# Moving the down path's inner products to GpSimd, respacing the contraction sums, and reordering dense work in a fused transformer block

## The diff under test

- The six products of the down path's inner weights go from VectorE, ahead of the first rope, to GpSimd, where they wait for the first 12 row maxima. Their last part lies in other memory, and ScalarE's wait for them stands before its first write of gelu input instead of before the contraction products.
- The sum of the output biases goes from VectorE to GpSimd.
- In the front, the cast of q's heads goes to ScalarE, and both tails follow on VectorE.
- The front's eight A units stand ahead of the transposes of the folded up weights; before, six did.
- The 24 contraction mixes are spread over steps 2 to 17 by the table `CON` (before: two in each of steps 2 to 13), with three buffers for products where there were four, and each `fold_down` waits for its share of the sums.
- GpSimd's gelu tails wait for both casts of heads (before: for the first).
- Places in the batch: down 0 from step 24 to 25, VectorE's second gelu tails from 27 to 29, x loads from 25 to 26 and from 21 to 23, and GpSimd's order.

```diff
@@ -69,16 +69,16 @@
     7: [("qk", 0)], 8: [("qk", 1)], 9: [("up", 1)], 10: [("qk", 2)], 11: [("qk", 3)], 12: [("up", 2)],
     13: [("maxT", 2)], 14: [("up", 3)], 15: [("out", 0), ("con", 0)], 16: [("out", 1), ("con", 1)],
     17: [("con", 2)], 18: [("up", 4)], 19: [("con", 3)], 20: [("up", 5)], 21: [("maxT", 3)], 22: [("up", 6)],
-    23: [("up", 7)], 24: [("down", 0)], 26: [("down", 1)], 28: [("maxT", 4)], 30: [("down", 2)],
+    23: [("up", 7)], 25: [("down", 0)], 26: [("down", 1)], 28: [("maxT", 4)], 30: [("down", 2)],
     31: [("down", 3)]
 }
 
 
 PLACE = {
-    "leave": 1, "invert": 1, "x_in": 25, "stats": 1, "norm": 3, "rope": (8, 12),
-    "turn": (10, 14), "gelu": (15, 25), "heads": (15, 26), "tails": (19, 27), "out_turn": (22, 6), "store": 18, "x_again": 21
+    "leave": 1, "invert": 1, "x_in": 26, "stats": 1, "norm": 3, "rope": (8, 12),
+    "turn": (10, 14), "gelu": (15, 25), "heads": (15, 26), "tails": (19, 29), "out_turn": (22, 6), "store": 18, "x_again": 23
 }
-POOL_ORDER = ("norm3", "guess", "rope0", "rope1", "hidden0", "norm0", "norm1", "residual", "hidden1", "norm2")
+POOL_ORDER = ("norm3", "guess", "rope0", "norm0", "rope1", "hidden0", "norm1", "residual", "norm2", "hidden1")
 PE_ORDER = (("A", "B", "D"), ("A", "B", "V", "D"))
 BANK = {}
 FRONT = ("xT", "qk")
@@ -86,8 +86,10 @@
 LN_OPS, ROPE_DVE, ROPE_POOL = 17, 8, 4
 HEAD, AGAIN, TAIL = (0, 0), (1, 2), (2, 1)
 STACK_DMAS = GROUP
-CON_FIRST = 2
+CON = (0, 0, 1, 0, 1, 2, 1, 2, 1, 2, 1, 1, 2, 2, 2, 2, 2, 2)
 AHEAD = 14
+CAST_AT = 6
+SUMS_DONE = (2 * 4 * OUTER - AHEAD + 1) // 2 + 1
 SHIFT_DMAS = 4
 
 
...
@@ -204,7 +206,7 @@
 
         fold_a = cut(0, HC * (EMB + 1)).rearrange("p (k e) -> p k e", k=HC)
 
-        path = [[path_t[:, 0:PATH_LAST], path_t[:, PATH_LAST:PATH]], [cut(24 * KB, PATH_LAST), cut(32 * KB, PATH - PATH_LAST)]]
+        path = [[path_t[:, 0:PATH_LAST], path_t[:, PATH_LAST:PATH]], [cut(24 * KB, PATH_LAST), mix_down[:, 0:PATH - PATH_LAST]]]
         raw_first = [qk_raw[:, :, :], cut(36 * KB, 4 * KB).rearrange("p (e n) -> p e n", e=2)]
         outer_tmp = x_in[:, :, :].rearrange("p t e -> p (t e)")
 
...
@@ -306,7 +308,7 @@
 
         def con_ops(s):
 
-            return [op for op in outer_ops(1) if CON_FIRST + op[0] // 2 == s]
+            return [op for op in outer_ops(1) if sum(CON[:s]) <= op[0] < sum(CON[:s + 1])]
 
         def outer_slot(i):
 
@@ -406,6 +408,18 @@
                     nc.gpsimd.tensor_tensor(new, new, old[:, :, None, :].broadcast_to([P, HC, 2, 2 ** n]),
                                             ALU.mult).then_inc(path_up, 1)
 
+            def inner_down():
+
+                pool.wait_ge(path_in[1], 32)
+                pool.wait_ge(max_done, 2 * SUMS_DONE)
+                for n in range(1, INNER):
+                    if n > 1:
+                        pool.wait_ge(path_down, n - 1)
+                    new = path_part(1, n).rearrange("p (k h j) -> p k h j", k=HC, j=2)
+                    old = path_part(1, n - 1).rearrange("p (k h) -> p k h", k=HC)
+                    nc.gpsimd.tensor_tensor(new, new, old[:, :, :, None].broadcast_to([P, HC, 2 ** n, 2]),
+                                            ALU.mult).then_inc(path_down, 1)
+
             def rope(front, t):
 
                 n = ROPE_DVE * front + 4 * t
@@ -425,7 +439,7 @@
 
             def tails(b, tp):
 
-                need(pool, g_head, 2 * (2 * b + tp) + 1)
+                need(pool, g_head, 2 * (2 * b + tp + 1))
                 nc.gpsimd.tensor_tensor(g_parts[:, 1, :HC // 2, :], g_raw[:, :HC // 2, :],
                                         g_parts[:, 0, :HC // 2, :].bitcast(F32), ALU.subtract).then_inc(g_low, 1)
 
@@ -464,6 +478,11 @@
             pool.wait_ge(v_set, 2)
             guess(0)
             inner_up()
+            inner_down()
+            pool.wait_ge(col_in, 16)
+            nc.gpsimd.tensor_tensor(out_bias[:, 1, :], out_bias[:, 1, :], out_bias[:, 2, :], ALU.add).then_inc(bias_step, 1)
+            pool.wait_ge(bias_step, 1)
+            nc.gpsimd.tensor_tensor(out_bias[:, 0, :], out_bias[:, 0, :], out_bias[:, 1, :], ALU.add).then_inc(bias_step, 1)
             batch(0, True, False)
             with pool.Fori(1, BATCH - 2) as b:
                 batch(b, False, False)
@@ -491,6 +510,8 @@
                     need(act, dense_done, count)
 
                     need(act, g_low if i % 4 < 2 else g_high, 2 * b + i // 4)
+                    if first and i == 0:
+                        act.wait_ge(path_down, INNER - 1)
                     for j in range(2):
                         k = 2 * (i % 4) + j
                         nc.scalar.activation(g_raw[:, k, :], ps_d[:, j * 2 * P:(j + 1) * 2 * P], ACT.Identity,
@@ -561,10 +582,9 @@
 
                 for i, _, far, _, (_, weight), _, made in ops:
                     if i == 0:
-                        act.wait_ge(path_down, INNER - 1)
                         act.wait_ge(con_in, 16)
-                    need(act, con_sum, max(made, i - 3))
-                    nc.scalar.activation(con_tmp[:, i % 4, :], far, ACT.Copy, scale=weight).then_inc(con_mul, 1)
+                    need(act, con_sum, max(made, i - 2))
+                    nc.scalar.activation(con_tmp[:, i % 3, :], far, ACT.Copy, scale=weight).then_inc(con_mul, 1)
 
 
             act.wait_ge(ones_set, 1)
@@ -583,6 +603,9 @@
                                      bias=qk_bias[:, i // 2, i % 2:i % 2 + 1]).then_inc(raw_ready, 1)
             act.dma_start(con_a, w_con_d).then_inc(con_in, 16)
             for k in range(HC):
+                if k == CAST_AT:
+                    act.wait_ge(rope_dve, 4)
+                    nc.scalar.activation(qk_slot(0, HEAD).bitcast(F32R), qk_slot(0, AGAIN), ACT.Copy).then_inc(first_cast, 1)
                 act.wait_ge(up_mixed, k + 1)
                 nc.scalar.activation(fold_a[:, k, :], ps_front[k % 4][:, 0:EMB + 1], ACT.Copy).then_inc(up_evac, 1)
             act.wait_ge(v_in, 16)
...
@@ -843,16 +854,14 @@
                                         ALU.subtract).then_inc(rope_dve, 1)
                 nc.vector.tensor_tensor(turned[:, 1, :], turned[:, 1, :], by_sin[:, 0, :],
                                         ALU.add).then_inc(rope_dve, 1)
-                dve.wait_ge(rope_dve, 4 + 3 * t)
-                nc.vector.tensor_copy(qk_slot(t, HEAD).bitcast(F32R), turned).then_inc(rope_dve, 1)
-                dve.wait_ge(rope_dve, 5 + 3 * t)
-                nc.vector.tensor_tensor(qk_slot(t, TAIL), qk_slot(t, AGAIN), qk_slot(t, HEAD),
-                                        ALU.subtract).then_inc(rope_pool, 1)
-
-            dve.wait_ge(col_in, 16)
-            nc.vector.tensor_tensor(out_bias[:, 1, :], out_bias[:, 1, :], out_bias[:, 2, :], ALU.add).then_inc(bias_step, 1)
-            dve.wait_ge(bias_step, 1)
-            nc.vector.tensor_tensor(out_bias[:, 0, :], out_bias[:, 0, :], out_bias[:, 1, :], ALU.add).then_inc(bias_step, 1)
+            dve.wait_ge(rope_dve, 6)
+            nc.vector.tensor_copy(qk_slot(1, HEAD).bitcast(F32R), qk_slot(1, AGAIN)).then_inc(rope_dve, 2)
+            dve.wait_ge(first_cast, 1)
+            nc.vector.tensor_tensor(qk_slot(0, TAIL), qk_slot(0, AGAIN), qk_slot(0, HEAD),
+                                    ALU.subtract).then_inc(rope_pool, 1)
+            dve.wait_ge(rope_dve, 8)
+            nc.vector.tensor_tensor(qk_slot(1, TAIL), qk_slot(1, AGAIN), qk_slot(1, HEAD),
+                                    ALU.subtract).then_inc(rope_pool, 1)
 
             ops = list(outer_ops(0))
             outer_sums(ops[:AHEAD])
@@ -973,7 +982,8 @@
 
                 if i == 0:
                     pe.wait_ge(path_down, INNER - 1)
-                    pe.wait_ge(con_sum, OUTER_OPS)
+
+                pe.wait_ge(con_sum, OUTER_OPS - 2 * (3 - i))
                 for j in range(2):
                     k = 2 * i + j
                     mm = nc.tensor.matmul(ps_d[:, j * EMB:(j + 1) * EMB], path_part(1, INNER - 1)[:, k * P:(k + 1) * P],
@@ -1081,7 +1091,7 @@
                                  fold_b[:, k, :], start=True, stop=True).then_inc(up_mixed, 1)
 
             pe.wait_ge(ones_in, 32)
-            for unit in range(SLOT - 2):
+            for unit in range(SLOT):
                 layout_a(0, unit)
             pe.wait_ge(outer_sum, OUTER_OPS)
             for c in range(EC):
@@ -1089,8 +1099,6 @@
                     mm = nc.tensor.transpose(ps_back[:, c, k // 4, k % 4 * P:(k % 4 + 1) * P],
                                              fold_b[:, k, c * P:(c + 1) * P], ident[:, :])
             mm.then_inc(up_back, 1)
-            for unit in range(SLOT - 2, SLOT):
-                layout_a(0, unit)
             transpose_max(0, 0, ps_dense[0])
             for unit in range(SLOT, LEAD):
                 layout_a(0, unit)
```

More of the change, by code:

```diff
@@ L186, in build @@
             con_a_t = early_sb("con_a", [P, HC, EMB])
-            con_tmp = early_sb("con_tmp", [P, 8, EMB])
+            mix_down = early_sb("mix_down", [P, 8 * EMB])[:, 4 * EMB:]
```

(15 more changed lines are left out.)

## The program it belongs to

```python
xn = (x - mean(x)) / sqrt(var(x) + 1e-5)
q, k, v = (xn @ W.T + b for W, b in ((Wq, bq), (Wk, bk), (Wv, bv)))     # 16 heads of 16
q, k = rope(q), rope(k)
attn = softmax(q @ k.T / 4)                                             # per head, 512 x 512
a = (attn @ v) @ Wo.T + bo
h = butterfly(xn @ W_exp + b_exp, up_weights)        # 10 stages of 2x2 mixes over 1024 features
h = butterfly(gelu(h + up_bias, exact), down_weights)
y = h @ W_con + b_con + down_bias
return x + a + y
```

## Baseline

| | |
|---|---|
| three runs, median (lowest to highest) | 814.5 us (812.76 to 817.5) |
| the profiled execution: time, span | 817.3 us, 815.5 us |
| mean granted TensorE clock | 0.931 of full speed |
| busy: TensorE, VectorE, ScalarE, GpSimd | 708.8, 596.3, 456.5, 173.2 us |
| TensorE busy in 60-140 us | 64.7 of 80 us |
| TensorE busy in each 100 us of 140-740 us | 90.8 to 92.6 us |
| chain that ended last: TensorE, VectorE, issue, ScalarE | 57%, 16%, 12%, 11% |
| L748, cast of the gelu output's heads, 32 times: shortest, median, longest | 0.682, 0.692, 2.732 us |
| L748, all 32 | 37.6 us |
| L753, VectorE's gelu tails, 16 times: shortest, median, longest | 1.214, 1.708, 3.261 us |

### Profiler output for the unedited kernel

One profiled execution on the slowest core, in us unless ns is written; L12 is line 12 of the kernel. 1 busy time (PEld: TensorE's weight loads), 2 busy tenths in 40 slices (PEclk: granted clock), 3 DMA queues, 4 the chain that ended last, 5 costly groups with the idle time before them and its releaser, 6 DMA issues.

```text
span 815.5 us, 13343 instructions
## 1 busy us (share of the span) xinstructions
PE 708.8 (87%) x4240; PEld 421.0 (52%) x4240; DVE 596.3 (73%) x1053; ACT 456.5 (56%) x817; POOL 173.2 (21%) x107
## 2 busy tenths in 40 slices
PE   3369868899998998899998998899899999889896
PEld 2235434564565555565565554555465546545554
DVE  5989977678865988678867887678867886676431
ACT  2625755636664566636665575646664675557550
POOL 4000231202412032302412052202311151200220
PEclk9757988999898999999999998999999999999878
DMA  9330011310240003310241003310241014100100
GB/s 335 118 119 1 2 52 53 118 41 2 105 139 30 17 1 129 116 39 1 103 143 39 1 13 118 116 39 1 104 142 40 2 46 143 55 19 2 53 1 26
DMA packets 31331, 53.47 MB, mean 66 GB/s; under 512 B 2996, under 2 KB 16820, under 8 KB 30020
## 3 DMA queue, kind: packets, MB, share of 16 engines
q1 hardware_dynamic: 18864, 39.90, 13.8%
q10 hardware_dynamic: 12436, 13.17, 4.9%
HBM read 14.72 MB, written 4.19 MB: 23 GB/s over the span
## 4 chain that ended last, share of the span: by engine, by line
PE 57%; DVE 16%; issue 12%; ACT 11%; DMA 1%; POOL 1%; DVEq 1%; SPq 0%; ACTq 0%; POOLq 0%
PE banks L957 13%; PE banks L1043 11%; PE banks L968 9%; PE banks L1022 8%; DVE row_max L672 6%; PE banks L931 6%; PE banks L1034 4%; ACT arena L529 3%; ACT arena L522 2%; PE banks L946 2%; ACT L529 2%; ACT arena L496 1%; DVE g_parts L748 1%; ACT qk_raw L511 1%; DVE stats L614 1%
## 5 line engine op out<-in xcount | busy, mean ns | idle before, releaser
L522 ACT ACTIVATE arena<-banks 128x512 f32<-128x512 f32 x512 | 276.6, 597 | 198.4 <-PE banks L1034 197.0
L672 DVE TENSOR_REDUCE row_max<-banks 128x1 f32<-128x512 f32 x512 | 325.0, 677 | 56.8 <-PE banks L1022 55.4
L1022 PE MATMUL banks<-stack 48*128 48x512 f32 x512 | 157.3, 521 | 50.5 <-DVE row_max L672 37.9
L1043 PE MATMUL banks<-arena 128*32 128x512 f32 x1024 | 146.0, 644 | 0.0
L1034 PE MATMUL banks<-stack 50*128 50x512 f32 x512 | 127.8, 427 | 10.0 <-ACT arena L522 9.0
L1022 PEld LDWEIGHTS banks<-stack 48*128 48x128 f32 x512 | 61.1, 193 | 141.8 <-DVE row_max L672 86.3
L957 PEld LDWEIGHTS banks<-xT_now,w_up 128*128 128x128 f32 x768 | 102.5, 202 | 45.0 <-DVE shift L685 10.7
L957 PE MATMUL banks<-xT_now,w_up 128*128 128x256 f32 x768 | 115.8, 303 | 6.0 <-DVE shift L685 2.6
L968 PEld LDWEIGHTS banks<-w_down,g_parts 128*128 128x128 f32 x768 | 96.6, 196 | 18.5 <-issue 12.0
L968 PE MATMUL banks<-w_down,g_parts 128*128 128x256 f32 x768 | 103.1, 292 | 2.4 <-ACT arena L496 2.4
L496 ACT ACTIVATE arena<-banks,gelu_bias 128x256 f32<-128x256 f32 x128 | 53.8, 471 | 71.6 <-PE banks L957 71.6
(11 more groups left out here) (82 smaller groups left out, 549.8 us busy)
## 6 DMA issues: line engine op xcount, KB each, us to landing
stack<-qk_parts SPq DMA_DIRECT2D x128, 192.0 KB
xT_now<-xT SPq DMA_DIRECT2D x8, 1024.0 KB, 8.1
arena<-x_d ACTq DMA_DIRECT2D x8, 512.0 KB, 3.5
out_d<-arena ACTq DMA_DIRECT2D x16, 256.0 KB, 3.2
x_in<-x_d ACTq DMA_DIRECT2D x7, 512.0 KB, 7.9
stack<-shift SPq DMA_DIRECT2D x128, 4.0 KB
fold_b<-w_exp_b_d SPq DMA_DIRECT2D x1, 1028.0 KB, 12.4
con_a<-w_con_d ACTq DMA_DIRECT2D x1, 1024.0 KB, 4.7
```

Source lines behind the costliest of these rows:

```text
L522: nc.scalar.activation(probs[:, kb % 2, 2 * pair + parity, :], ring_b[:, u % RING_B, :], ACT.Exp, scale=SCALE).then_inc(exp_done, 1)
L672: nc.vector.reduce_max(row_max[:, g % 2, parity, pair, qb:qb + 1], ring_a[:, u % RING_A, :], AX.X).then_inc(max_done, 1)
L1022: nc.tensor.matmul(ring_a[:, u % RING_A, :], stack[r:r + PROD, g, 0, slot, qb * P:(qb + 1) * P], stack[r:r + PROD, g, 1, slot, :], start=T ...
L1043: mm = nc.tensor.matmul(ps_o[32 * i:32 * i + 2 * HD, :], v_ones[:, kb, head_of(g, i), :], probs[:, kb % 2, i, :], start=kb == 0, stop=kb = ...
```

## Timing with the edit

The changed kernel takes 778.06 us (median of four runs, 771.94 to 781.43) against 813.63 us before (810.88 to 817.5). A second set of four runs on another occasion had a median of 775.2 us (0.9515, 0.9442 to 0.9588).

A forecast was written before the change was run, and what follows sets the result against it. It took TensorE, busy 91 to 93 of every 100 us, as the bound, so only its idle time could be won: 14 + 1.5 + 3.5 = 19 us, of which about 15 were kept, giving 799.5 us, range 788 to 811.

The forecast's parts named there:

- the collision: Steady batches, both gelu halves: VectorE held up beside GpSimd, behind TensorE stops of 1.81 and 1.18 us per batch.
- The cast: First gelu half: second cast of heads, 2.73 us beside GpSimd's tails, short again once they follow; about 1.4 us per batch.
- VectorE's second tails: Second gelu half: tails of 2.21 us beside GpSimd, moved two steps later, cost about 0.6 us less per batch.
- Down 0: Step 25: placed later, it fills ScalarE's gelu hole; nothing was counted for it.
- The last batch: End of the kernel: counted like the steady batches, one of seven at 2.0 us each.
- The front: Before the batches: cast on ScalarE and bias sums on GpSimd about 1 us, A units ahead of transposes about 0.5 us.
- inner products on VectorE: Front: removing these 5.01 us gives nothing, as VectorE sat another 1.42 us behind them, waiting for ScalarE.
- The first batch: First batch, crowded on VectorE: the cast fault (1.4 us) and the spread sums (2 us) give about 3.5 us.
- Spreading the mixes: First batch: spreading the contraction sums over more steps gives 2 us.
- The other side: Steps 29 and 30: down 2 waits for VectorE's tails, some 2.2 us in 8 batches, giving back 18 us, about 818 us.

## Looking back

### Why the forecast had the direction and the collision but less than half of the size

The forecast was 799.5 us, 15 us faster; the kernel took 778.06 us, 36 us faster (ratio 0.9551). In what follows, a batch is the work on one sequence, in 32 steps; batches 1 to 6 are the steady ones, and steps 16 to 18 stand behind the first half of the gelu.

The main cause is the second cast of gelu heads in the first gelu half, and what followed it: 22 of the 36 us. In the kernel before, GpSimd started its subtraction of tails after the first cast, and VectorE's second cast, issued 0.2 us later, did not advance until GpSimd was done: 2.7 us instead of 0.69. The row maxima behind it came late, TensorE stopped for 1.8 us for want of a free ring bank, and behind the stop its granted clock was half (1.2 of 2.4 GHz) for 3.4 or 6.8 us. With GpSimd waiting for both casts and nothing else changed, the old kernel took 792.2 us against 814.4, 22 us less; with that wait alone undone, the new one took 797.9 us against 775.2, 23 us more. The next largest part is the set of new places in the batch: with these alone put back, the new kernel took 789.2 us, 14 us more.

**The cast, forecast at 1.4 us per batch.** This is the step that failed by its size. Steps 16 to 18 of a steady batch shrank by 3.2 to 4.7 us, 22 us over six batches. The forecast held that only TensorE's own idle time could be won back, priced the cast at 1.4 us of a stop of 1.81 us, 8.4 us for six batches, and then cut the whole sum from 19 to 15 us for waits on ScalarE. What could be won was not only idle time. The forecast left out the rows behind the stop: eight products of 1.81 us where the usual is 1.06. A batch in which the stop came without the clock drop took 7.0 us for these steps, one without a stop 5.2, one with 3.4 us at half clock 8.4, one with 6.8 us 9.8. So the stop was worth 1.8 us and the clock none, 1.4 or 2.8 us. On clocks, the Trainium skill ("TensorE: Matmul & The Clock Gate", "The HAM clock gate") says that there are two states, half and full, set by how busy the array has been; the traces agree on the two states, with 0.50 and 1.00, and in most batches the drop stands right behind the stop.

**VectorE's second tails, forecast at 0.6 us per batch from moving them by two steps.** The collision with GpSimd was read rightly: they took 2.2 us before and 1.2 after. Between the two kernels steps 23 to 31 of six batches fell by 2.6 us in the first trace and 5.1 in the second, around the 3.6 of the forecast. But that difference hides two opposed effects, and the forecast had neither: the new wait makes GpSimd start later and hold those tails longer, and the move then wins that back too. With the wait alone, steps 23 to 31 of six batches grew from 174.5 to 179.2 us; with the tails back at step 27 in the changed kernel they took 185.8 us against 169.4, with half clock in each batch, and the kernel 790.6 us, 15 us more. Some of the 15 us comes with the other new places, see the next paragraph. So the two edits are a pair: the one removes a collision and worsens the next, the other takes that one away.

**Down 0 (the first quarter of the down product) at step 25, in the time that ScalarE spends on the gelu, counted as nothing.** TensorE's stop of 1.01 us at step 26 for an exponential, there in every steady batch before, is gone after. But with down 0 new and only VectorE's tails back at step 27, TensorE stopped for 2.14 us at step 28, where it stops for 1.38 us with all places old, and the kernel was as slow as that one (790.6 and 789.2 us). So its new place brings nothing without the move of the tails; it was not tried alone, and the new places of the x loads and of GpSimd's work were not either.

**The last batch, not counted apart.** It fell from 100.7 to 91.6 us between the first two traces, 9 us, more than any other batch, where the sum had counted 2 us as for the others. Steps 16 to 18 gave 4.0 us of it, steps 23 to 31 2.7 us, and steps 0 to 15, where a stretch of 3.4 us at half clock was gone, 1.6 us. In all its time at half clock fell from 27.3 to 10.2 us. How much of that is the change stays open: in the second trace of the changed kernel the batch took 92.7 us, and with the wait alone undone, so with the long cast in it, 93.7 us.

**The front, forecast at 1.5 us.** It was 2.3 us shorter in the first trace and 0.9 in the second. Which of its three edits did this was not tried. That the 5.0 us of inner products on VectorE would bring nothing like 5 us was right: in the kernel after VectorE idles 5.56 us for ScalarE in their place, and before it sat 1.42 us behind them.

```profile
20.59 1.23 DVE L844 TENSOR_TENSOR qk_parts<-qk_raw,cos_sin 128x1024 f32<-128x1024 f32 x1 [5.56 <-ACT qk_raw L602]
```

**The first batch, forecast at 3.5 us.** Spreading the mixes is worth 2.3 us in steps 4 to 13, near the 2 us of the forecast: put back to two per step in the changed kernel, these steps took 30.8 us instead of 28.3. The 1.4 us for the cast do not show: steps 16 to 18 took 11.0 us before, with 6.8 us at half clock, and 10.7 after, with 10.2. In the first pair of traces the whole batch gained nothing (106.6 and 106.7 us), with 30.5 us of it at half clock instead of 19.7; in the second trace of the changed kernel, with 18.3 us at half clock, it took 101.7 us.

**The other side**, a wait of down 2 for VectorE's tails at step 29 that would give back 18 us, exists but is 1.10 us and not 2.2, and the stops of 1.01 and 1.18 us that each steady batch had at steps 26 and 28 are gone for it.

### What to carry to other kernels

Where VectorE and GpSimd both work on SBUF, look for the one VectorE instruction that takes several times its usual length; a single wait that keeps GpSimd back until VectorE's short operation is through was worth 22 of 814 us here. Price a stop of TensorE not by its length alone but with the rows behind it: if the granted clock falls there, a stop of 1.8 us cost between 1.8 and 4.7 us here. After moving one collision away, look at the next place where the same two engines meet, for the wait shifts them against each other.

### What the runs showed of the hardware

- In these rows VectorE and GpSimd wait for each other for whole instructions. The cast issued at 398.42 us beside GpSimd's subtraction (398.24 to 400.58 us) ended at 401.14 us, 0.56 us after it, which is nearly the whole of its usual 0.69 us. VectorE's own subtraction of two SBUF tiles, issued at 245.46 us, ended at 247.88, 1.09 us after GpSimd's end at 246.79; alone it takes 1.2 us. It goes the other way too: in the kernel before, GpSimd's product of two SBUF tiles, issued at 343.04 us beside VectorE's subtraction (341.95 to 344.16 us), ended at 344.65, 0.49 us after it, where its shortest takes 0.62 us. Row maxima from PSUM took 677 ns on average in both kernels, and two of them beside GpSimd's subtraction took 1.28 us together (at 385.36 us in the kernel after). The Trainium skill ("SBUF — State Buffer", "Terms", the row on the shared port pair) puts it as a lock: "the loser **fully blocks**, it doesn't share bandwidth"; these rows agree.

```profile
341.95 2.21 DVE L753 TENSOR_TENSOR g_parts<-arena,g_parts 128x1024 fp32r<-128x1024 f32 x1
...
343.04 1.61 POOL L437 TENSOR_TENSOR arena<-arena,o_inv 128x256 f32<-128x256 f32 x1
```

- The clock drop behind one and the same stop differs: in six steady batches of the changed kernel with the wait undone, the stop of 1.8 us was followed once by none, four times by 3.4 us and once by 6.8 us at half clock. The size of the gain of an edit that removes a stop therefore has a spread that no single batch shows.
- The long stretch of half clock that begins at about 30 us in the front varied between executions of the same kernel, 40.96 us in one profile of the changed kernel and 23.89 us, with 10.2 us more later, in the other.
